# Later scatters, maxima ahead of the sorted rows, and turns moved on TensorE in a fused two-layer kernel

## The edit

Five moves; no arithmetic is changed.

- SyncE issues set 1's maxima (`nmT` into `qs`) before it waits for the scatters and reads the sorted rows, not after.
- The pace of the scatters goes from 3 tiles for 2 scatters (from the fifth) to 8 tiles for 5 (from the third). Before, the last scatter waited for the 16th maximum. Now the last three wait for exponentials 1, 3 and 4, and GpSimd cuts those tiles' bands between them.
- TensorE reads the first two experts' numbers at set 1's tile 4, not 7.
- Of the six turns of sorted rows, the last two move from tiles 6 and 7 to tiles 5 and 6, so that tile 5 has two.
- TensorE's `turn(1, 0)` of the second LayerNorm stands ahead of the last output projection and its wait, not behind.

```diff
                 for s in (pair, pair + 1):
-                    if s == 1:
-                        sorted_rows()
                     sp.wait_ge(S["nmT_r"], s + 1)
                     for h in range(HPS):
                         sp.dma_start(qs[s % 2][R_MAX:R_MAX + 3, h, :], nmT[3 * h:3 * h + 3, :]).then_inc(S["mp_in"], 16)
+                    if s == 1:
+                        sorted_rows()
                     if pair == 0:
                         expert_weights(s)
...
+            w = 0
             for k in range(TOPK):
                 pool.wait_ge(S["slot_r"], k + 1)
                 for i in range(TILES):
                     tiles = SCATTER_EVERY[0] * (k * TILES + i - SCATTER_FIRST) // SCATTER_EVERY[1]
                     if tiles > 2 * TILES:
-                        pool.wait_ge(S["p_r"], tiles - 2 * TILES)
+                        while w < tiles - 2 * TILES:
+                            keep_band(w)
+                            w += 1
                     elif tiles > 0:
                         pool.wait_ge(S["max_r"], tiles)
                     pool.indirect_dma_start(out=xs_d, ...).then_inc(S["sorted"], 16)
-            for w in range(2 * TILES):
+            for w in range(w, 2 * TILES):
                 keep_band(w)
...
-                    if (s, i) == (1, TILES - 1):
+                    if (s, i) == (1, 4):
                         pe.wait_ge(S["expert_r"], 1)
                         for t in range(2):
                             expert[t] = pe.value_load(tile_expert[0:1, t:t + 1], min_val=0, max_val=EXPERTS - 1)
                     values(s, i)
...
-                    if s == 1 and i in TURN_AT:
-                        turn_rows(TURN_AT.index(i))
+                    for k in range(N_TURN if s == 1 else 0):
+                        if TURN_AT[k] == i:
+                            turn_rows(k)
...
             for i in range(WARM):
                 pe.matmul(bank(2)[:, 0:P], minus[:, :], minus[:, :], start=True, stop=True)
+            turn(1, 0)
             pe.wait_ge(S["att_r"], 2 * SETS)
             out_part(SETS - 1, 4, TILES)
-            turn(1, 0)
...
-TURN_AT = (2, 3, 4, 5, 6, 7)
-SCATTER_FIRST, SCATTER_EVERY = 4, (3, 2)
+TURN_AT = (2, 3, 4, 5, 5, 6)
+SCATTER_FIRST, SCATTER_EVERY = 2, (8, 5)
```

More of the change, by code:

```diff
@@ L518, in _, with keep_band @@
             assert n == N_CST, n
+            def keep_band(w):
+                pool.wait_ge(S["p_r"], w + 1)
+                v = pt[w % 3][:, :, 0, :]
+                pool.affine_select(out=v, in_=v, compare_op=ALU.is_ge, fill=0.0, base=0,
+                                   pattern=[[0, HPS], [-1, P]], channel_multiplier=1).then_inc(S["kept_p"], 1)
             pool.wait_ge(S["xs_zero"], 16)
             pool.wait_ge(S["xn0_r"], 2)
+            w = 0
             for k in range(TOPK):
@@ L532, in _ @@
                                             in_=xn0[:, i, :], in_offset=None).then_inc(S["sorted"], 16)
-            def keep_band(w):
-                pool.wait_ge(S["p_r"], w + 1)
-                v = pt[w % 3][:, :, 0, :]
-                pool.affine_select(out=v, in_=v, compare_op=ALU.is_ge, fill=0.0, base=0,
-                                   pattern=[[0, HPS], [-1, P]], channel_multiplier=1).then_inc(S["kept_p"], 1)
-            for w in range(2 * TILES):
+            for w in range(w, 2 * TILES):
                 keep_band(w)
```

## What the kernel has to compute

```python
xn = _layernorm(x)
x = x + attention(xn, Wqkv, bqkv, Wout, bout) + experts(xn, wqkv, w1, w2)
xn = _layernorm(x)
x = x + ssm(xn, W_in, conv_k, ...) + fp4_ffn(xn, w_gate, w_up, w_down)

# attention
scores = jnp.where(|i - j| <= 64, q @ k.T * scale, neg)
out = softmax(scores) @ v @ Wout + bout

# experts: a router picks 2 of 8 for each token
top_logits, idx = jax.lax.top_k(logits, 2)
weights = softmax(top_logits)
out[token] = sum over its 2 experts of weight * (silu(a) * g) @ w2[e].T   # a, g = split(x @ w1[e].T)

# ssm: convolution of 4 taps, u = silu(xc), delta = softplus(...), then the recurrence
h = exp(delta * A) * h + delta * u * B
y = sum(h * C)
```

## The kernel as it stood

| | |
|---|---|
| time, median of 3 runs | 346.82 us (345.01 to 347.26) |
| the profiled execution | 342.73 us, span 341.0 us (slowest core) |
| spans of the 8 cores | 329.7 to 341.0 us |
| TensorE busy | 258.0 us (76%) |
| VectorE busy | 228.3 us (67%) |
| ScalarE busy | 161.4 us (47%) |
| GpSimd busy | 158.5 us (46%) |
| mean granted TensorE clock, this core | 0.872 |

### Its profile

The page is one execution under the profiler, slowest core; times in us unless marked ns, Lnnn a source line. Parts: engine busy times, 40 slices in busy tenths (PEclk is TensorE's granted clock), DMA queues, the critical chain, the costliest instruction groups (busy, mean ns, idle before and its releaser), DMA issues. The chain is left out here.

```text
span 341.0 us, 5702 instructions; the slowest of 8 cores (329.7 to 341.0 us)
## 1 busy us (share of the span) xinstructions
PE 258.0 (76%) x2006; PEld 162.1 (48%) x2006; DVE 228.3 (67%) x464; ACT 161.4 (47%) x248; POOL 158.5 (46%) x178
## 2 busy tenths in 40 slices
PE   0787575969979999998989987986730337787665
PEld 0445243847746777776667774342410102442213
DVE  3477287994255333337866957347798789889993
ACT  2262156463744344420257633346796774444450
POOL 7300745451300000004455400008999999898990
PEclk9997555595999999999999996998695577999999
DMA  7767852875635111111110000038621457120001
GB/s 175 205 228 134 183 143 67 324 190 190 98 81 92 34 31 33 31 56 33 34 34 22 18 2 0 0 81 173 145 66 38 133 194 192 70 62 0 1 0 31
DMA packets 23555, 30.88 MB, mean 91 GB/s; under 512 B 4736, under 2 KB 15680, under 8 KB 22696
## 3 DMA queue, kind: packets, MB, share of 16 engines
q1 hardware_dynamic: 22088, 28.23, 32.6%
q0 software_dynamic: 1024, 2.10, 2.0%
q10 hardware_dynamic: 416, 0.20, 0.4%
HBM read 24.32 MB, written 6.09 MB: 89 GB/s over the span
## 5 line engine op out<-in xcount | busy, mean ns | idle before, releaser
L664 ACT ACTIVATE pt<-ps 128x1024 f32<-128x1024 f32 x32 | 32.1, 1024 | 22.4 <-PE ps L929 22.2
L574 POOL TENSOR_TENSOR ks<-du,qs 128x512 f32<-128x512 f32 x32 | 39.7, 1278 | 0.0
L1335 DVE TENSOR_REDUCE negmax<-ps 128x4 f32<-128x768 f32 x32 | 29.8, 954 | 13.7 <-issue 5.4
L560 POOL DMA_INDIRECT x_in<-sorted_y_d,slot x8 | 8.0, 1003 | 63.5 <-DMA sorted_y_d<-sres 58.9
L929 PE MATMUL ps<-qs,ks 76*128 76x128 bf16 x256 | 31.2, 239 | 6.7 <-DMA qs<-nmT 3.2
L539 POOL TENSOR_SCALAR_AFFINE_SELECT pt<-pt 128x512 f32<-128x512 f32 x26 | 20.1, 774 | 32.6 <-ACT pt L664 32.5
L1152 PE MATMUL ps<-w1T,ident 128*128 128x512 f32 x44 | 23.0, 649 | 13.5 <-DVE w1T L1508 13.3
L753 ACT ACTIVATE ps<-delta,A_s 128x512 f32<-128x512 f32 x32 | 21.8, 691 | 21.7 <-DVE w1T L1502 21.3
L531 POOL DMA_INDIRECT sorted_x_d<-xn,slot x16 | 15.7, 980 | 32.3 <-DVE slot L1300 22.1
L905 PE MATMUL ps<-ks,qs 73*64 73x192 bf16 x256 | 21.5, 309 | 11.0 <-issue 7.0
L929 PEld LDWEIGHTS ps<-qs,ks 76*128 76x128 bf16 x256 | 23.1, 108 | 12.8 <-issue 3.7
(11 more groups left out here) (278 smaller groups left out, 601.5 us busy)
## 6 DMA issues: line engine op xcount, KB each, us to landing
qs<-b_d SPq DMA_DIRECT2D x32, 256.0 KB, 6.1
w1T<-in_w1T SPq DMA_DIRECT2D x2, 1408.0 KB, 10.3
ks<-k_parts_d SPq DMA_DIRECT2D x36, 72.0 KB
qs<-q_parts_d SPq DMA_DIRECT2D x12, 192.0 KB
sorted_x_d<-zeros SPq DMA_DIRECT2D x1, 1472.0 KB, 9.1
cs<-c_d SPq DMA_DIRECT2D x5, 256.0 KB, 10.4
w2T<-in_w2T SPq DMA_DIRECT2D x2, 512.0 KB, 5.2
sorted_y_d<-u SPq DMA_DIRECT2D x4, 256.0 KB, 2.3
```

The source lines that it names most:

```text
L574: pool.tensor_tensor(dBu[g][k % RING], du[:, g, h * HALF:(h + 1) * HALF], bs[k % B_RING], ALU.mult).then_inc(S[("dBu0_r", "dBu1_r")[g]], 1)
L664: act.activation(pt[w % 3][:, :, :, :], bank(2 * (i % 2), 2), ACT.Exp, scale=float(DH) ** -0.5).then_inc(S["p_r"], 1)
L1335: dve.tensor_reduce(negmax[:, i, :].rearrange("p (b h) -> p b h", b=2), score_rows(s, i), AX.X, ALU.max, negate=True).then_inc(S["max_r"], 1)
```

## Expected

The prediction took a serial chain as the bound: set 1's exponentials, turns of the sorted rows, experts on TensorE. Gains of 3.5 there and 3 at the LayerNorm turn made 6.5 us off 346.8, about 340.5; range 335.5 to 345.

## Measured

Change in run time: -3.6%.

The changed kernel takes 332.39 us (median of 4 runs, 331.64 to 333.37) against 346.45 us before (median of 4); the ratio is 0.9638 with a 95% interval of 0.9565 to 0.971, so about 12.5 us of 346.45 (10.0 to 15.1) are gone. The spans of the 8 cores are 326.2 to 330.3 us. The slowest core is core 1 in both profiles.

What follows compares the result with a forecast made beforehand.

Steps and rivals of the forecast that it cites:

- The wait for the maxima and the low clock behind it: TensorE before set 1's exponentials: with the maxima sent first, the idle gap goes (3 us), full clock saves about 2.5 more.
- TensorE waits again: At the first turn, wanted near 81 us: sorted rows land near 84 to 85, so only 2 to 5 us remain.
- The LayerNorm turn: Before the output projection: turn and convolution's wait go, 2 us, and 1 to 2 more if the clock stays up.
- Experts' numbers and turns: Before the experts: numbers read earlier, nothing priced; last turn's move out of the tail counted within the 2 to 5 us.
- The pace of the scatters: Last scatter moves from 59.80 to near 70 us, sorted rows follow, issued at 73 to 75; no gain counted.

## Afterwards

### Why the prediction fell short

The forecast was 340.5 us, 335.5 to 345, a gain of 6.5 us (346.8 less 6.5 is 340.3); measured were 332.39 us, and 12.5 us by the ratio. The main cause of the measured gain is the order in SyncE's queue: with set 1's maxima sent ahead of the sorted rows, and nothing else changed, the kernel took 336.86 us, ratio 0.9798, which is 7.0 of the 12.5 us. Moving the LayerNorm turn alone gave ratio 0.9897, about 3.5 us. Two steps of the forecast failed: it took 2 us off the gain of the new order for a wait of TensorE that came to 0.34 us at most, and it gave the scatters' new pace no gain at all. By the stages the 6 us or so that it missed lie in four places: 2.4 us in the stage of the maxima on cores 0 to 3, 1.7 from the first exponential to the experts (5.2 for 3.5), 1.3 in the experts and 0.8 in the convolution (3.8 for 3).

1. **The wait for the maxima and the low clock behind it: right.** The forecast counted 3 us for the wait and 2.5 for the clock. With the order alone changed the wait on core 1 fell from 3.17 to 0.50 us, the granted clock behind it from 78 us on was 1.00 (2.4 GHz) instead of partly half of that, and the stretch from the first exponential to the first turn went from 25.6 to 20.7 us (medians of the cores): 4.9. What TensorE did before the clock fell was to idle those 3.17 us. The Trainium skill says in "TensorE: Matmul & The Clock Gate", "What's actually happening", that the gate follows how busy the engine has been recently; the trace agrees, 0.59 with the wait and 1.00 without it.

2. **"TensorE waits again", so that only 2 to 5 us of this gain remain: this step failed.** The forecast let the sorted rows land at 84 to 85 us and the first turn want them at 81. Its own 5.5 us would have put the turn at 82.6 (88.10 less 5.5), not at 81. In the changed kernel the rows were there near 82.3 us and the turn came at 82.91 on core 1, right behind the values, without a wait; on cores 3 and 5 it waited 0.34 and 0.31 us, on the others 0.1 or nothing. Core 1's gain from the first exponential to the experts' first product was 6.6 us (38.3 to 31.7), not 3.5. The delay from the last scatter to the issue of the rows was carried over from before, when it was 7 us (59.80 to 66.92) while the expert weights filled the DMA (share 0.99). Now the last scatter begins at 70.19, when the share is 0.32, and the rows are issued 2.4 us later; with the new pace alone, in the old order, it was 2.4 us too (69.26 to 71.71 on core 2). That the load of the DMA makes the difference is read from these shares; no run changed it alone. The wait was missed by 0.6 us only on core 1, so this margin is thin and in part luck. In the whole kernel the later scatters still cost a little here: with the old pace put back the stretch from the first exponential to the first turn took 20.5 us, not 21.4.

3. **The LayerNorm turn: right in mechanism, the clock's term too small.** Forecast were 2 us for the order and 1 to 2 for the clock, of which the sum took 3. With the turn alone moved, the kernel took 340.91 us, ratio 0.9897; from the end of the filler products (run ahead of the last output projection) to the end of the eighth convolution product every core took 6.6 us, where it had been 8.4 to 11.2. The order gave 1.8 us, seen on the one core that had the full clock before. The clock gave 1.3 to 2.8 us more on the other seven (sixteen products in 7.03 us, not 9.48, on core 1).

4. **Experts' numbers and turns: the first not priced, the second not for what it did.** With both put back in the changed kernel, the turns took 11.2 instead of 10.4 us and the experts 52.8 instead of 51.6. This is 2.0 us in the stages; the whole time (332.58 us) does not resolve it. The experts' part is mostly the clock at their start: where the last turn and its copy stood right ahead of them again, seven of eight cores took 4.3 to 5.1 us for their first eight products, where 2.63 is the time at the full clock.

5. **The pace of the scatters: seen only as a cost, it is also a gain; this step failed as well.** On cores 0 to 3 the stage of the maxima fell from 20.3 to 17.9 us. With the old pace put back it took 21.9 to 22.9 us there, with only the opening burst of six put back 19.8 to 24.7, and on cores 4 to 7 it was 17.4 us nearly throughout. With the old pace it also varied from one execution to the next: 19.6 to 22.0 us on cores 0 to 3 before, 19.6 to 24.7 with only the turn moved. Yet the pace alone, without the new order, made the kernel slower, 345.49 us and ratio 1.0057, because TensorE then waited 6.7 to 8.3 us for set 1's maxima behind the last scatter.

Three things stay open: how much of the whole time the pace is worth once the maxima go first (ratio 0.9703 without it, 0.9638 with it, intervals overlapping; up to the experts' start it is 2.4 us on cores 0 to 3 and none on the others), why the bursts hold VectorE, and which of the two moves in point 4 counts.

### What to carry to other kernels

A small transfer on which the next stage hangs belongs ahead of any wait for a large one in the same queue; the price of the wrong place here was the wait (1.8 to 3.6 us) and, behind it, a stretch of TensorE at half clock. Before a delay read from one trace is carried over to a new place, look at what loaded the DMA there: 7 us from the last scatter to the next issue were 2.4 us once the weights were through. Moves that meet in one stage are not summed from single ones: here the pace alone loses, and behind the new order it shortens its stage.

### What the runs showed of the hardware that was not expected

Runs of six to eight scatters on GpSimd, back to back (one each 1.24 us), held VectorE for 1.2 to 5 us on cores 0 to 3, though its input was complete and its operation reads no buffer of theirs. With the old pace put back in the changed kernel it idled 4.19 us on core 3 until 47.44, when the scores had been done by 43.62. On core 5 sixteen scatters in a row, in the run with only SyncE's order changed, left the stage at 17.0 us. In the changed kernel, where the fifth scatter waits for the third tile's maximum, VectorE has no such idle time inside the stage on cores 0 to 3. Why one half of the chip behaves so is not shown, and no run tried it.
